# Gate logits from eight extra columns of the value and output products, gate and route in one block

### What does this kernel compute?

```python
def kernel(x):
    a = _ln_c(x)                                   # (v - mean) / sqrt(var + 1e-6)
    q, k, v = heads(a @ qkv_w.T + qkv_b)
    attn = softmax((q * scale) @ k.T + rel_h + rel_w)
    x = x + (attn @ v) @ proj_w.T + proj_b
    t = _ln_t(x)                                   # eps 1e-5
    gate = t @ Wg.T + bg                           # 8 logits a token
    vals, idx = top_k(gate, 1)                     # softmax of one value: weight 1
    h = silu(t @ W1[idx].T) * (t @ W2[idx].T)
    return x + h @ W3[idx].T
```

### What was edited?

The gate's weights stand beside the value weights in the first product (200 columns instead of 192), so that each token's raw row product with the gate is there as `key_logits`; 8 small DMAs during attention put it in the residual's token order, as columns 192 to 200 of `x_sb`. At the start of the gate block, six matmuls fold the gate's weights into the output projection, which has 200 columns too. The residual addition then adds the logits as well. After each root, four VectorE operations scale and shift them. The matmuls that turn the normalised rows and multiply them by the gate are gone. `gate` and `route` are one block; the high part of the normalised rows is made on ScalarE straight from `x_sb`, the low part on GpSimd, and both may go on while the route runs. Cut to its core:

```diff
-        w = [sb("qkv_w_top", [P, 3 * D]), sb("qkv_w_tail", [P, 3 * D])]
+        w = [sb("qkv_w_top", [P, QKV]), sb("qkv_w_tail", [P, QKV])]
...
                     nc.scalar.activation(tiles.rearrange("p h t d -> p t h d"),
-                                         ps[:, V_PS + i, 0:2 * D].rearrange("p (t h d) -> p t h d", t=2, h=HEADS),
-                                         ACT.Copy).then_inc(v_copied, 1)
+                                         both[:, :, 0:D].rearrange("p t (h d) -> p t h d", h=HEADS), ACT.Copy).then_inc(v_copied, 1)
+                    nc.scalar.activation(g.key_logits[:, n * TPS + 2 * i:n * TPS + 2 * i + 2, :], both[:, :, D:XW], ACT.Copy).then_inc(v_copied, 1)
...
-                            nc.tensor.matmul(out, tokens[:, keys], weights[:, 2 * D:3 * D], start=(k == 0), stop=False)
-                        last = nc.tensor.matmul(out, ones[:, 0:P], bias16[:, 2 * D:3 * D], start=False, stop=True)
+                            nc.tensor.matmul(out, tokens[:, keys], weights[:, 0:XW], start=(k == 0), stop=False)
+                        last = nc.tensor.matmul(out, ones[:, 0:P], bias16[:, 0:XW], start=False, stop=True)
...
+            for i in range(2):
+                for h in range(2):
+                    consts += [(tokens[i * 64:(i + 1) * 64, :, k, h], keys[h * 64:(h + 1) * 64, :, i, k]) for k in range(2)]
...
-def gate(nc, g):
+def gate_and_route(nc, g):
...
+            def normalize(s):
+                pool.wait_ge(shift_done, root_of(s) + 1)
+                if s >= SLOTS:
+                    pool.wait_ge(tn_lo_done, s - SLOTS + 1)
+                for i in range(TPS):
+                    t = TPS * s + i
+                    last = nc.gpsimd.tensor_scalar(tn[:, s % SLOTS, i, :], g.x_sb[:, t, 0:D], rstd[:, t:t + 1], shift[:, t:t + 1], ALU.mult, ALU.add)
+                last.then_inc(tn_ready, 1)
+            def split_low(s):
+                pool.wait_ge(tn_ready, s + 1)
+                pool.wait_ge(tn_hi_done, TPS * (s + 1))
+                both = parts[:, s % SLOTS]
+                nc.gpsimd.tensor_tensor(both[:, :, 1, 0:D], tn[:, s % SLOTS], both[:, :, 0, 0:D], ALU.subtract).then_inc(tn_lo_done, 1)
+                pool.wait_ge(tn_lo_done, s + 1)
+                nc.gpsimd.tensor_copy(both[:, :, :, D:ROW_PART], both[:, :, :, P:D]).then_inc(tails_doubled, 1)
+            for first, last in ROOTS:
+                for s in range(first, last):
+                    normalize(s)
+                for s in range(first, last):
+                    split_low(s)
...
+            def normalize_high(s):
+                act.wait_ge(shift_done, root_of(s) + 1)
+                if s >= SLOTS:
+                    act.wait_ge(tn_stored[s % SLOTS], 16 * (s // SLOTS))
+                for i in range(TPS):
+                    t = TPS * s + i
+                    nc.scalar.activation(parts[:, s % SLOTS, i, 0, 0:D], g.x_sb[:, t, 0:D], ACT.Identity,
+                                         scale=rstd[:, t:t + 1], bias=shift[:, t:t + 1]).then_inc(tn_hi_done, 1)
...
-                if LAG + 1 <= b < STEPS + LAG + 1:
-                    turn_normalized(b - LAG - 1)
-                if b == LAG + 2:
-                    pe.wait_ge(gate_split, 6)
-                if b >= LAG + 2:
-                    gates(b - LAG - 2)
+            turn_attention(0)
+            pe.wait_ge(ones_set, 3)
+            fold_gate()
+            turn_attention(1)
+            pe.wait_ge(fold_copied, 2)
+            for s in range(STEPS):
+                if 0 < s < STEPS - 1:
+                    turn_attention(s + 1)
+                project_out(s)
...
+            def logits(r):
+                first, last = ROOTS[r]
+                n, of = TPS * (last - first), slice(TPS * first, TPS * last)
+                dve.wait_ge(root, 2 * r + 2)
+                nc.vector.tensor_tensor(g.gates[:, of], g.x_sb[:, of, D:XW], wide(rstd[:, of], E), ALU.mult).then_inc(logits_done, 1)
+                dve.wait_ge(shift_done, r + 1)
+                nc.vector.tensor_tensor(from_shift[:, of], wide(shift[:, of], E), per_tile(gate_sum[:], n), ALU.mult).then_inc(logits_done, 1)
+                dve.wait_ge(logits_done, 4 * r + 2)
+                nc.vector.tensor_tensor(g.gates[:, of], g.gates[:, of], from_shift[:, of], ALU.add).then_inc(logits_done, 1)
+                dve.wait_ge(logits_done, 4 * r + 3)
+                nc.vector.tensor_tensor(g.gates[:, of], g.gates[:, of], per_tile(g.gate_bias[:], n), ALU.add).then_inc(logits_done, 1)
...
-        gate(nc, g)
-        route(nc, g)
+        gate_and_route(nc, g)
```

More of the change, by code:

```diff
@@ L39 @@
 SCALE = HD ** -0.5
+EXPERTS = 8
+XW = D + EXPERTS
+QKV = 3 * D + EXPERTS
+AT_Q, AT_K = XW, XW + D
 EPS_ATT, EPS_FFN = 1e-6, 1e-5
@@ L466, in products @@
                         pe.wait_ge(xt_lo_ready, 2 * n + 2)
-                    nc.tensor.matmul(ps[:, QK_PS + m, :], weights[:, m * P:(m + 1) * P], tokens, start=(k == 0), stop=False)
+                    nc.tensor.matmul(ps[:, QK_PS + m, :], weights[:, AT_Q + m * P:AT_Q + (m + 1) * P], tokens, start=(k == 0), stop=False)
                 if n == 0 and m == 0:
-                    pe.wait_ge(bias_split, 3)
-                nc.tensor.matmul(ps[:, QK_PS + m, :], bias16[:, m * P:(m + 1) * P], ones[:], start=False, stop=True).then_inc(qk_ready, 1)
+                    pe.wait_ge(bias_split, 2)
+                nc.tensor.matmul(ps[:, QK_PS + m, :], bias16[:, AT_Q + m * P:AT_Q + (m + 1) * P], ones[:], start=False, stop=True).then_inc(qk_ready, 1)
             def values(n):
@@ L956 @@
 FT = 128
-EXPERTS, F = 8, 469
+F = 469
 FC = 118
@@ L971 @@
 R = 2 * S
-def gate(nc, g):
-    LAG = 3
+ROUTE_TABLES = {"tri": [P, P], "ones": [P, P], "expert": [P, EXPERTS, TT], "run": [P, EXPERTS, TT], "fills": [P, EXPERTS, T // FT],
+                "tile_no": [P, FFN_TILES, EXPERTS], "group_no": [P, SG, TT], "lane_no": [P, P], "tile": [P, TT], "lane_of": [P, 1]}
+HALF_TABLES = ("tri", "ones", "group_no", "lane_no")
+def gate_and_route(nc, g):
+    E = EXPERTS
+    LAG, HI_LAG = 3, 3
     ROOTS = ((0, 2), (2, 4), (4, 6), (6, 7), (7, 8))
     BANKS, SLOTS = 3, 3
-    CONSTS = 16 * (7 + len(ROUTE_TABLES))
+    CONSTS = 16 * (6 + 8 + len(ROUTE_TABLES))
+    FULL = T // FT
+    LT = 8
     ended = {last - 1: r for r, (_, last) in enumerate(ROOTS)}
@@ L1004, in gate @@
         root, root_done, shift_done, tn_ready = sem("root"), sem("root_done"), sem("shift2_done"), sem("tn_ready")
-        last_ready = sem("last_tn_ready")
         tn_hi_done, tn_lo_done, tails_doubled = sem("tn_hi_done"), sem("tn_lo_done"), sem("tails_doubled")
         x1_stored, tn_stored = sem("x1_stored"), [sem(f"tn_stored{j}") for j in range(SLOTS)]
-        tt_ps_ready, tt_ready, gate_ready, gate_copied = sem("tt_ps_ready"), sem("tt_ready"), sem("gate_ready"), sem("gate_copied")
-        gate_split = sem("gate_split")
-        block = ctx.enter_context(nc.Block())
[L1012 to L1017, removed]
+        folded, fold_copied, base_chain, logits_done = sem("folded"), sem("fold_copied"), sem("base_chain"), sem("logits_done")
+        tri, ones, expert, run, fills, tile_no, group_no, lane_no, tile, lane_of = (g.route_tables[name] for name in ROUTE_TABLES)
+        best, which, hot, cand = sb("best", [P, TT]), sb("which", [P, TT]), sb("hot", [P, E, TT], F16), sb("cand", [P, TT, E])
+        total, upto, place = sb("total", [P, E, TT]), sb("upto", [P, E, TT]), sb("place", [P, E, TT])
+        over, tiles, ends, before = sb("over", [P, E, FULL]), sb("tiles", [P, E]), sb("ends", [P, E]), sb("before_", [P, E])
+        passed, experts_f, slot_f, slot = sb("passed", [P, FFN_TILES, E]), sb("experts_f", [P, FFN_TILES]), sb("slot_f", [P, TT]), sb("slot", [P, TT], I32)
+        group_i, group, lane = sb("group_i", [P, TT], I32), sb("group", [P, TT]), sb("lane", [P, TT])
+        group16, tile16 = sb("group16", [P, TT], F16), sb("tile16", [P, TT], F16)
+        in_group, in_lane = sb("in_group", [P, SG, TT], F16), sb("in_lane", [P, TT, P], F16)
+        by_group = sb("by_group", [P, 2, SG, TT], F16)
+        found, vacant = sb("found", [P, SG]), sb("vacant", [P, SG])
+        count_ps, found_ps = psum("count_ps", [P, 2 * E * TT]), psum("found_ps", [P, HALF])
+        route_chain, hot_ready, counted, halved = sem("route_chain"), sem("hot_ready"), sem("counted"), sem("halved")
+        group_ready, group_scaled, placed, found_ready = sem("group_ready"), sem("group_scaled"), sem("placed"), sem("found_ready")
+        block = ctx.enter_context(nc.Block())
         @block.sync
@@ L1082, in turn_attention, with fold_gate @@
                     last.then_inc(at_ps_ready, 1)
+            def fold_gate():
+                for at_col, lhs, rows in ((0, g.proj_out[:, :, 0:C], C), (E, g.proj_out[:, :, C:], C + 1), (2 * E, None, P)):
+                    for c in range(2):
+                        of = ones_c[:] if lhs is None else lhs[:, c, :]
```

(149 more changed lines are left out.)

183 lines of the change are left out of this document (51 added, 132 removed).

### What does the profiler show before the change?

How to read it: one execution, slowest core, us unless ns; L and a number is a source line. 1 busy time by engine, 2 the same in 40 slices (tenths; PEclk the granted TensorE clock), 3 DMA queues, 4 the chain that set the end, 5 groups by cost and what they waited for, 6 DMA issues and landing times. The chain is left out here.

```text
span 873.1 us, 32049 instructions
## 1 busy us (share of the span) xinstructions
PE 787.0 (90%) x11834; PEld 480.5 (55%) x11834; DVE 712.1 (82%) x1013; ACT 629.0 (72%) x1143; POOL 290.2 (33%) x437
## 2 busy tenths in 40 slices
PE   4999839999999999999999999999989628999994
PEld 1678803444444444444444444444468625999994
DVE  5976767999999999999999989999527665888883
ACT  3676605888888888888888888888955524666662
POOL 5630000013343333302233233421114403587762
PEclk9999958999999999999999999999989757999998
DMA  6356973444555545445454544544043504555640
GB/s 178 82 140 189 361 227 98 104 126 137 138 145 138 131 133 140 116 118 143 117 136 134 146 137 134 153 124 109 4 164 119 173 29 74 116 127 126 145 109 14
DMA packets 89802, 114.21 MB, mean 131 GB/s; under 512 B 40267, under 2 KB 56809, under 8 KB 88210
## 3 DMA queue, kind: packets, MB, share of 16 engines
q1 hardware_dynamic: 79248, 80.35, 34.0%
q0 software_dynamic: 9184, 26.16, 11.2%
q10 hardware_dynamic: 1314, 6.95, 2.1%
HBM read 77.23 MB, written 33.19 MB: 126 GB/s over the span
## 5 line engine op out<-in xcount | busy, mean ns | idle before, releaser
L921 DVE TENSOR_REDUCE neg_max<-max_ps 128x1 f16<-128x1024 f32 x384 | 452.2, 1221 | 39.3 <-PE max_ps L762 32.3
L904 ACT ACTIVATE probs<-ring_ps 128x512 f32<-128x512 f32 x768 | 413.7, 596 | 67.8 <-PE ring_ps L796 58.4
L796 PE MATMUL ring_ps<-q_side,k_side 113*32 113x512 f16 x3072 | 239.2, 383 | 7.9 <-DMA q_side<-rel_split 4.3
L808 PE MATMUL out_ps<-probs,values 128*32 128x256 f32 x3072 | 199.4, 379 | 0.2 <-ACT probs L904 0.2
L762 PE MATMUL max_ps<-k_side,q_side 48*128 48x256 f16 x1536 | 136.8, 278 | 15.9 <-ACT ident L879 9.3
L808 PEld LDWEIGHTS out_ps<-probs,values 128*32 128x32 f32 x3072 | 92.2, 110 | 70.5 <-ACT probs L904 0.7
L658 POOL COPY max_copies<-neg_max 128x32 f16<-128x32 f16 x48 | 10.2, 212 | 348.1 <-DVE neg_max L921 348.1
L796 PEld LDWEIGHTS ring_ps<-q_side,k_side 113*32 113x32 f16 x3072 | 73.2, 94 | 92.8 <-ACT probs L904 39.2
L762 PEld LDWEIGHTS max_ps<-k_side,q_side 48*128 48x128 f16 x1536 | 49.0, 95 | 120.0 <-issue 69.5
L1493 PE MATMUL hid_ps<-slot_t,w_top 128*118 128x128 f16 x312 | 68.5, 219 | 2.4 <-DMA slot_t<-slot_rows 2.2
L1497 PE MATMUL hid_ps<-slot_t,w_tail 128*118 128x128 f16 x312 | 68.3, 219 | 0.0
(11 more groups left out here) (238 smaller groups left out, 1336.3 us busy)
## 6 DMA issues: line engine op xcount, KB each, us to landing
q_side<-rel_split SPq DMA_DIRECT2D x384, 64.0 KB, 2.3
q_side<-qk_split SPq DMA_DIRECT2D x192, 64.0 KB, 2.5
rel_split<-expert_weights ACTq DMA_DIRECT2D x6, 1024.0 KB, 4.9
rel_split<-expert_weights SPq DMA_DIRECT2D x6, 1024.0 KB, 6.0
q_side<-qk_split SPq DMA_DIRECT2D x48, 128.0 KB, 2.8
k_side<-qk_split SPq DMA_DIRECT2D x144, 32.0 KB, 1.8
token_rows<-tn_parts SPq DMA_DIRECT2D x8, 512.0 KB, 3.3
expert_weights<-in_w_t POOLq DMA_DIRECT2D x32, 117.2 KB, 3.0
```

Of the source, the lines that this page charges most:

```text
L796: last = nc.tensor.matmul(ring_ps[turn_of(k) % BANKS][at:at + COLS, :], k_side[slot(s)][:, tile * P + at:tile * P + at + COLS], queries, s ...
L808: last = nc.tensor.matmul(out_ps[quarter * 2 * HD:(quarter + 1) * 2 * HD, :], values[j][:, tile, :], probs[:, u % 2 * GROUP + 2 * i + quar ...
L904: nc.scalar.activation(probs[:, u % 2 * GROUP + i, :], ring_ps[turn_of(k) % BANKS][:], ACT.Exp).then_inc(exp_done, 1)
L921: nc.vector.tensor_reduce(neg_max[:, j % 2, t:t + 1], max_ps[t % 2][:], AX, ALU.max, negate=True).then_inc(tile_max, 1)
```

### How long did it take before?

| what | value |
|---|---|
| time, median of 3 runs | 874.74 us |
| span of the profiled execution | 873.1 us |
| PE busy | 787.0 us (90%) |
| DVE busy | 712.1 us (82%) |
| ACT busy | 629.0 us (72%) |
| POOL busy | 290.2 us (33%) |
| `project` and its tables | up to about 60 us |
| `gate` | 642 to 705 us |
| `route` | 705 to 725 us |
| `experts` | 725 us to the end |

### Faster or slower?

Run time went down by 1.2%.

The changed kernel takes 863.22 us (median of 4 runs, 861.64 to 866.88) against 874.97 us (median of 4 runs, 871.36 to 876.18): 11.75 us less. The ratio on record, taken over the runs and not from the two medians, is 0.9883 with a 95% interval of 0.9851 to 0.9915. The profiled execution is the slowest of the four, 866.88 us; its span is 8.0 us shorter than that of the profile before (865.1 against 873.1 us).

A forecast was written before the change was run, and what follows sets the result against it. The prediction took the serial stretch between attention and the experts, where nothing overlaps, as what the change shortens: 874.7 us - 18 us (earlier route start) + 1.5 us (columns and copies), about 858 us, range 852 to 867 us.

The forecast's parts named there:

- Two terms of the sum: Between attention and the experts: the route starts 18 us earlier, near 687 us, and itself stays about 20 us long.
- The main cause of the gain: Between normalising the last tokens and the route's first reduction: a 16.2 us tail through five engines leaves the path.
- The route itself stays about 20 us: The route on VectorE, 705.49 to 725.4 us before, keeps its length of about 20 us.
- So it is hidden: GpSimd's 36 us on the normalised rows end about 696 us, last store by 700 us, before the route's end near 707 us.
- The steps: Gate steps five to eight: about 21 us instead of 23.6 us, without splits and transposes but with the logits operations.
- The slower case named: Beside the route GpSimd stretches to 72 us, last store near 734 us, kernel about 884 us; slower given 0.03.
- The 1.5 us paid for columns and copies: Eight more columns in the value products and sixteen small ScalarE copies cost about 1.5 us.

### Why was the prediction right, and which steps missed?

The forecast was 858 us, 852 to 867 us; measured were 863.22 us. Faster it is, and for the reason given. Two terms of the sum missed: the route took 4.3 us longer than forecast, and it started 15.1 us earlier, counted from attention's end, instead of 18 us. Behind the one wholly, and behind the other for the most part, lies what the forecast left out: VectorE's waits for GpSimd.

**The main cause of the gain held.** The forecast took the 16.2 us between the last shift and the route's first reduction as a tail that leaves the path. In the profiles it went from 16.2 us to 0.7 us, -15.5 us, as the logits now need four short operations behind the last root. The forecast led that tail through five engines; the trace before shows four in it, VectorE, GpSimd, ScalarE and TensorE. That most of the gain comes from making the rows beside the route, not from dropping matmuls, is shown by holding the route back until the rows are made: with all else as changed, the kernel took 870.45 us, 0.9993 of before (0.9962 to 1.0024), and the route waited 11.49 us for GpSimd. Its profile says most and not all: from the first residual to the list of tokens it took 70.8 us, against 75.8 us before and 63.8 us as changed, so that 7 of 12 us were lost.

**"The route itself stays about 20 us" missed.** It took 24.2 us, in both profiles of the changed kernel. With GpSimd's work on the rows left out it took 19.9 us again, and so it did when it was held back until that work was done.

**"So it is hidden" missed.** GpSimd's work was priced rightly: 36 us were expected, 35.4 us measured, and it was done at 707.3 us, 11 us ahead of the list of tokens. (That is later than the forecast's 696 us: it started 5 us later and stood idle 7.6 us for ScalarE's high parts.) The forecast asked only whether it would end in time. But while a GpSimd instruction ran, VectorE's next operation often stood until it ended: an operation on 128x8 took 2.00 us instead of 0.17 us, through the end of a normalisation and a whole subtraction of 1.64 us. Leaving GpSimd's rows out shortened steps and route from 63.0 to 52.5 us together, 10.5 us, and the median from 861.43 to 850.18 us beside it, where TensorE's clock at the gate's start may be part of the difference. Of the 10.5 us, 4.3 lie in the route and 6.2 in the steps. Leaving only the 128x768 subtractions out gave back 8.0 us of it.

**The steps were too short in the forecast.** From the first residual to the route's start about 37 us were expected, a microsecond of folding included; it was 39.6 us, and the folding came before the first residual. Without GpSimd's rows it was 33.3 us: the saving of the removed splits and transposes was larger than forecast, and the same waits took it back and more. Here is the luck in the number: with the waits truly at nothing, as the forecast had them, the kernel would have come out at or below the lower end of its range of 852 to 867 us (850.18 us measured, or 863.2 - 10.5 = 852.7 us as an estimate). A saving taken too small and a wait left out made up for each other.

**The slower case named** was GpSimd's time doubling, with an end behind the route's. It was nearly the other way round: GpSimd's subtractions kept their length (1.644 us here, 1.643 us before for the weights), its normalisations took 16.8 us in sum against 15.7 us with the route held back and its copies 5.4 against 5.0 us, so beside the route GpSimd lost 1.5 us where VectorE lost 4.3 us. That rival had the right two engines and mostly the wrong loser.

**The 1.5 us paid for columns and copies** is a term that no run shows: the kernel before with that part alone measured 1.0011 of before (0.9982 to 1.0040). The profile of the changed kernel had attention end 3.9 us later; other executions with the same instructions up to there ended it up to 2.9 us earlier and 2.8 us later, so this is not charged to the change. All of them ended it later than the one profile before, and the interval leaves room for up to 3.5 us: what this part costs stays open.

The Trainium skill's page "SBUF — State Buffer", section "SBUF: two separate sides", says that VectorE and GpSimd share a pair of ports by an exclusive lock, held for a whole instruction, which concerns VectorE operations in a two-port mode, or with two SBUF inputs against a GpSimd instruction that reads SBUF. This case's traces agree: the stretched operations `place<-place,before_` and `cand<-gates_sb,best` have two SBUF inputs, and the 2.00 us operation ended 0.02 us after GpSimd's subtraction, in both profiles of the changed kernel. The runs show that VectorE waits for GpSimd's instructions; that it waits for these ports was not tested apart.

What stays open: whether the lost 10.5 us could be won back by putting GpSimd's work on another engine was not tried; the kernels that showed them leave the work out.

### What carries over to other kernels?

Work moved off the critical path is hidden only if it neither ends late nor takes something that the path uses. Here GpSimd's work ran beside a serial chain of short VectorE operations, and nothing on the path waited for its results: yet 35.4 us of it that ended 11 us early took back 10.5 us, about half of what the kernel would have gained. Look for such pairs ahead of the change in the timelines of both engines, and look first at the operations of the chain that read two operands from SBUF.

### What did the hardware show that was not expected?

Not every VectorE operation waits. Beside a GpSimd subtraction from 689.57 to 691.21 us, VectorE's residual additions (one operand in PSUM) and statistics (one input) ran at their usual lengths: 0.566 us and 0.344 us on average in the changed kernel's gate, against 0.553 us (with 384 columns instead of 400) and 0.344 us before. The route's addition with `count_ps` took 0.42 us beside a GpSimd copy, right after its neighbour with two SBUF inputs had taken 1.74 us. One input is no safe sign, though: the multiplication of `cand` by a constant took 0.58 us beside a GpSimd copy instead of 0.29 us.

TensorE's granted clock at the gate's start fell to 0.50, the lower of its two levels (1.2 of 2.4 GHz), in some executions and stayed at 1.00 in others. Two stretches of the start: the changed kernel, then the kernel without GpSimd's rows (from:to, length, busy us of PE, PEld, DVE, ACT and POOL with counts, granted clock, DMA share, GB/s).

```profile
648.00:650.00 2.00, 2.00 (x12) 2.00 (x13) 0.00 (x0) 0.90 (x2) 0.77 (x1) 0.52 0.91 353
...
646.00:648.00 2.00, 2.00 (x17) 2.00 (x18) 1.56 (x7) 1.08 (x2) 2.00 (x1) 1.00 1.02 409
```

What TensorE did before does not tell the two apart: in the last 5 us of attention it was busy for 3.4 us in every profile. The changed kernel's first residual came 8.6 us after attention with the fall, and without GpSimd's rows 5.5 us at 1.00, a difference of about 3 us that has to be taken out before two profiles are compared. Why one execution has the fall and another has not stays open.
